# Two of the eight masked copies of the keys made by GpSimd in layers two and three

## The chip, the cores and the metric

The kernel runs as one program on one core of a Trainium2 chip. The metric is the device time of an execution in microseconds. The profile is one execution of its own, with the start and the end of every instruction on each engine: TensorE (PE, its weight loads PEld), VectorE (DVE), ScalarE (ACT), GpSimd (POOL) and SyncE (SP), which here only issues DMAs.

## The reference

The input x has 32 sequences of 32 tokens with 144 features, the condition c one row of 144 for each sequence. Four stages follow each other:

```
x = block_0(x, c)      # attention and MLP, both modulated by c; exact gelu
x = block_1(x, c)      # the same, with a layernorm of q and k in each head
x = x + (rotate(x @ U) - x @ U) @ U.T    # U from a QR, the rotation is expm of a matrix made from c
x = block_3(x, c)      # like block_0, with tanh gelu

# the attention of a block: 16 heads of 9 features, over the 32 tokens of a sequence
q, k, v = split(h @ W_qkv + b)
attn = softmax(einsum('thd,khd->hkt', q, k) * 9 ** -0.5)
out  = (attn @ v) @ W_proj + b
```

Everything is float32. The kernel calls the blocks 0, 1 and 2 "layers one, two and three" (its variable n is 0, 1, 2).

## The kernel before

The 1024 tokens lie in eight tiles of 128 (four sequences of 32 tokens each). Each layer first normalises and modulates x, projects q, k and v tile by tile, runs the attention, and then an MLP. Each engine has its own program, written out by hand in the order in which it issues. Between engines stand only semaphores: `wait_ge(s, v)` holds the engine, and everything behind it in its queue, until s has come to v.

Layer one does its attention in another way (by 16 keys of a head) and is not touched. Layers two and three run a loop over steps `st` of 0 to 11. Step st does the scores of tile st, the transposition of the probabilities of tile st - 1, the values of tile st - 2, the transposition of the output of tile st - 3, and the projection of tile st - 4.

The scores of a tile are 16 products. TensorE multiplies a block of 32 query columns by `kexp`, in which each group of 32 keys stands eight times over, one copy for each head of a half of the features (72 features, eight heads of nine). Copy j has all rows but the nine of head j set to zero. So `kexp` is made from the transposed keys `kT` (72 x 512 for a **pair** of tiles, p = 0 to 3) by eight masked copies of 72 x 512: in layer two `key * kscale[j] + kbias[j]`, in layer three `key * kmask[j]`. `kexp` has two buffers, used in turn by the pairs; `kT` has one.

Who does what for pair p:

- TensorE transposes q and k of the two tiles (`qk_transpose`, L626) in step 2p - 2.
- ScalarE, in `spread(p, 0)` (L1362), copies q to `qT`, waits until the copies of pair p - 1 are made from `kT` (`k_dve`, `k_act`), copies the keys to `kT` (L1375, semaphore `k_sb`) and makes masked copy 0. In the next step, `spread(p, 1)`, it makes copies 1 and 2 (`k_act`). In its queue `spread(p, 0)` stands behind the exponential of tile 2p - 3, and ahead of the exponential of tile 2p - 2.
- VectorE, in `spread_keys(p)` (L1060), makes copies 3 to 7 (L1069 or L1071, `k_dve`). In its queue they stand behind the row maximum (L1107) and the subtraction (L1111) of tile 2p - 2 and ahead of the normalisation (L1118, L1121) of tile 2p - 4 and the maximum of tile 2p - 1.
- TensorE's `scores(t)` (L639) of the tiles 2p and 2p + 1 wait for `q_sb`, `k_act` and `k_dve`.

GpSimd, in the attention of these layers, copies the values v of the first four tiles into the block form `vexp` (16 copies, L1547, semaphore `v_spread`) when their projections are there, then those of the other four tiles in the same way. After both it adds the gated outputs to x, tile by tile (L1478). The values of tiles 4 to 7 wait for the second batch. In layer two all eight projections are made ahead of the loop; in layer three those of tiles 4 to 7 are made inside the loop, in steps 0 to 3.

Of the kernel before, what the change touches and what calls it, by code (L numbers as in the profile page):

```python
# [9 lines left out]
ALU = mybir.AluOpType  # L10
# [4 lines left out]
SEQ, TOK, D = 32, 32, 144  # L15
T = SEQ * TOK // P
B = P // TOK
C = D // 2
# [40 lines left out]
def fused_blocks(nc, x_in, cond_t, ada_w, qkv_w, proj_w, fc1_w, fc2_w, qk_gb, rot_w, p_in, pt_in,  # L59
                 eye, head_mask, below, skew, pair_mask, out):  # L60
    with ExitStack() as ctx:
# [3 lines left out]
        def sem(name):  # L65
            return ctx.enter_context(nc.semaphore(name))
# [124 lines left out]
        qkv_ps, qkv_sb = sem("qkv_ps"), sem("qkv_sb")  # L191
        qk_xc, qk_sq, qk_ss, qk_rstd, qk_norm = (sem(s) for s in ("qk_xc", "qk_sq", "qk_ss", "qk_rstd", "qk_norm"))
        v_spread = sem("v_spread")
        qkT_ps, q_sb, k_sb, k_act, k_dve = sem("qkT_ps"), sem("q_sb"), sem("k_sb"), sem("k_act"), sem("k_dve")
        s_ps, max_done, sub_done, exp_done = sem("s_ps"), sem("max_done"), sem("sub_done"), sem("exp_done")
        pT_ps, pT_sb, o_ps, o_sb = sem("pT_ps"), sem("pT_sb"), sem("o_ps"), sem("o_sb")
        oT_ps, oT_sb, pr_ps, gated1, x_mid = sem("oT_ps"), sem("oT_sb"), sem("pr_ps"), sem("gated1"), sem("x_mid")
# [16 lines left out]
        cf = [1.0 / factorial(i) for i in range(9)]  # L214
        EX0, EX1 = (3, 4), (5, 6)
        K_ACT = 3

        def fc1_bank(h, m):
            return 3 + m if m < MC - 1 else 1 + h
# [76 lines left out]
        def _(pe):  # L296
# [232 lines left out]
            for n in range(NB):  # L529
# [100 lines left out]
                def scores(t):  # L630
                    p = t // 2
                    pe.wait_ge(q_sb, 4 * na + p + 1)
                    pe.wait_ge(k_act, 4 * na + p + 1)
                    pe.wait_ge(k_dve, 4 * na + p + 1)
                    if t >= 2:
                        pe.wait_ge(sub_done, T * n + t - 1)
                    for c in range(2):
                        for b in range(B):
                            mm = pe.matmul(ps[TOK * b:TOK * b + TOK, t % 2, c * 256:(c + 1) * 256],  # L639
                                           qT[0:C, c, t * P + b * TOK:t * P + (b + 1) * TOK],  # L640
                                           kexp[0:C, p % 2, c, (t % 2) * B + b, :, :],
                                           start=True, stop=True)
                    mm.then_inc(s_ps, 1)
# [150 lines left out]
        def _(v):  # L794
# [229 lines left out]
            for n in range(NB):  # L1024
# [35 lines left out]
                def spread_keys(p):  # L1060

                    v.wait_ge(k_sb, 4 * na + p + 1)
                    if na or p >= 2:
                        v.wait_ge(s_ps, T * n + 2 * p - 2)
                    for j in range(K_ACT, HC):
                        dst = kexp[0:C, p % 2, :, :, j, :]
                        src = kT[:].rearrange("p (c b t) -> p c b t", c=2, t=TOK)
                        if n == 1:
                            ins = v.tensor_scalar(dst, src, kscale[:, j:j + 1], kbias[:, j:j + 1], ALU.mult, ALU.add)  # L1069
                        else:  # L1070
                            ins = v.tensor_scalar(dst, src, kmask[:, j:j + 1], None, ALU.mult)  # L1071
                    ins.then_inc(k_dve, 1)
# [195 lines left out]
        def _(a):  # L1268
# [42 lines left out]
            for n in range(NB):  # L1311
# [50 lines left out]
                def spread(p, part):  # L1362

                    if part == 0:
                        a.wait_ge(qkT_ps, 4 * na + p + 1)
                        dst = qT[0:C, :, 2 * p * P:2 * (p + 1) * P]
                        src = ps[0:C, 4, :].rearrange("p (c t) -> p c t", c=2)
                        if n == 1:
                            a.activation(dst, src, ACT.Identity, bias=gb[:, 1:2], scale=gb[:, 0:1]).then_inc(q_sb, 1)
                        else:  # L1370
                            a.copy(dst, src).then_inc(q_sb, 1)  # L1371
                        if na or p:
                            a.wait_ge(k_dve, 4 * na + p)
                            a.wait_ge(k_act, 4 * na + p)
                        a.copy(kT[:], ps[0:C, 5, :]).then_inc(k_sb, 1)  # L1375
                        a.wait_ge(k_sb, 4 * na + p + 1)
                        if na or p >= 2:
                            a.wait_ge(s_ps, T * n + 2 * p - 2)
                    for j in (range(0, 1) if part == 0 else range(1, K_ACT)):
                        dst = kexp[0:C, p % 2, :, :, j, :]  # L1380
                        src = kT[:].rearrange("p (c b t) -> p c b t", c=2, t=TOK)
                        if n == 1:
                            ins = a.activation(dst, src, ACT.Identity, bias=kbias[:, j:j + 1], scale=kscale[:, j:j + 1])
                        else:
                            ins = a.activation(dst, src, ACT.Copy, scale=kmask[:, j:j + 1])
                    if part == 1:
                        ins.then_inc(k_act, 1)
# [72 lines left out]
        def _(g):  # L1460
# [36 lines left out]
            for n in range(NB):  # L1497
                if n == 0:
                    roots(CH_START)
                if n != 1:  # L1500
                    ln_rstd(2 * n, 0)
                ln_rstd(2 * n, 1)
                if n == 0:
                    def pad_values(t):

                        g.wait_ge(qkv_sb, t + 1)
                        if t >= 2:
                            g.wait_ge(v_heads, t - 1)
                        for i in range(2):
                            ins = g.tensor_scalar(vpad[:, t % 2, 0:DH * TOK].rearrange(  # L1510
                                "p (d w) -> p d w", w=TOK)[:, :, HEADS * i:HEADS * i + HEADS],
                                vraw[:, t, :].rearrange("p (k d) -> p d k", k=HEADS), m01[:, i:i + 1], None, ALU.mult)
                        ins.then_inc(v_padded, 1)

                    g.memset(vb[:], 0.0)
                    g.wait_ge(ld_const, 16 * 4)
                    for i in range(2):
                        for q in range(2):
                            ins = g.tensor_scalar(vpad[:, q, DH * TOK + HEADS * i:DH * TOK + HEADS * i + HEADS],
                                                  ident[:, 0:HEADS], 0.0, m01[:, i:i + 1], ALU.mult, ALU.add)  # L1520
                    link(ins)
                    roots(HT - 1)
                    for st in range(ATT0):
                        roots(1)
                        if 0 <= st - 2 < T:
                            pad_values(st - 2)
                        if 0 <= st - 6 < T:
                            add_delta(n, st - 6, gated1, x_mid)
                        roots(1)
                        if st == T + 3:  # L1530
                            g.wait_ge(x_mid, st - 5)
                            g.wait_ge(ada_ps, NB)
                            g.wait_ge(gseq_ps, NB)
                            link(g.memset(hT[R:P, MC - 1, :], 1.0))
                            ln_rstd(1, 0)
                for h in range(2 if n else 0):

                    g.wait_ge(qkv_sb, T * n + HT * (h + 1))
                    if n == 2:
                        g.wait_ge(o_ps, 2 * T)  # L1540
                    for b in range(B):
                        for q in range(G4):
                            src = qkv[TOK * b:TOK * b + TOK, HT * h:HT * h + HT, 2 * D:].rearrange(
                                "p t (g s d) -> p t g s d", g=4, s=G4)[:, :, :, q, :]
                            dst = vexp[TOK * q:TOK * q + TOK].rearrange(
                                "p (t b) g (s d) -> p t b g s d", b=B, s=G4)[:, HT * h:HT * h + HT, b, :, q, 0:DH]
                            link(g.tensor_copy(dst, src))  # L1547
                    g.sem_inc(v_spread, 1)
                for t in range(0 if n else T, T):
                    add_delta(n, t, gated1, x_mid)  # L1550
                    if t == HT:
                        ln_rstd(2 * n + 1, 0)
                ln_rstd(2 * n + 1, 1)
                if n == 0:
                    roots(2 + MC)
                    g.wait_ge(st_v, 16 * 2 * B)
                    for st in st_gates:
                        g.wait_ge(st, 16)
                    g.wait_ge(rstd_ready, 4)
                    link(g.memset(vexp[:], 0.0))  # L1560
                    for q in range(B):
                        link(g.memset(vexp[32 * q:32 * q + 32].rearrange(
                            "p s g (h d) -> p (s g) h d", h=G4)[:, :, q, DH:VW], 1.0))
                for t in range(T):
                    add_delta(n, t, gated2, x_end)
                    if n == 0:
                        roots(1)
                    if n == 0 and t == HT:
                        ln_rstd(2, 0)
# [80 lines left out]
```

## Time and profile before

| | us |
|---|---|
| median of 3 runs | 488.1 (484.09 to 492.44) |
| the profiled execution's own time | 491.04 |
| its span, from the first to the last instruction | 489.1 |
| TensorE, weight loads | 369.7, 254.7 busy |
| VectorE, ScalarE, GpSimd | 276.1, 117.6, 125.7 busy |

The span is the stretch that the trace covers. Busy time counts the instructions' durations, and an engine that is busy half the span can still be the one that the others wait for in some stretch. The attention loop of layer two lies at about 297 to 336 us of the span, that of layer three at about 404 to 452 us. The mean granted clock of TensorE was 0.783 of its full speed.

### The profile page before, as it was taken

To read this page: it belongs to the slowest core of one execution; us is meant where nothing else is said; L and a number is where in the kernel's file an instruction comes from. 1 tells how busy PE (TensorE), PEld (TensorE's weight loads), DVE (VectorE), ACT (ScalarE), POOL (GpSimd) and SP (SyncE) were. 2 spreads that over 40 slices of the span, in tenths; PEclk is the share of its full clock that TensorE was granted. 3 is DMA by queue.
4 is the path that set the end of the run, shared out by engine and by line. 5 is a ranking of instruction groups with operands and counts; after the bars stand their busy time and mean duration, and the time that the engine had idled before them with its cause. 6 is when DMAs were issued, how large, how long until landed. Compare 5 with 4: busy or idle time off the path is not lost.

```text
span 489.1 us, 12917 instructions
## 1 busy us (share of the span) xinstructions
PE 369.7 (76%) x5529; PEld 254.7 (52%) x5529; DVE 276.1 (56%) x922; ACT 117.6 (24%) x222; POOL 125.7 (26%) x234
## 2 busy tenths in 40 slices
PE   1485659794788898889489755875899479887786
PEld 1443337383677787779138323553376233455436
DVE  5435664348899975666842678766311534465421
ACT  1000000200120012222121048752223044553030
POOL 5321112012333332132323273012121231052103
PEclk9998665555585657779799885999899575889799
DMA  8800004729300000000000300000000000000001
GB/s 213 198 0 0 1 0 114 167 52 206 119 4 3 4 5 3 3 5 3 0 1 2 127 0 1 3 1 3 0 2 0 1 0 0 1 3 1 1 0 50
DMA packets 13272, 15.87 MB, mean 32 GB/s; under 512 B 5640, under 2 KB 11504, under 8 KB 12896
## 3 DMA queue, kind: packets, MB, share of 16 engines
q1 hardware_dynamic: 11932, 14.37, 11.8%
q10 hardware_dynamic: 1284, 0.68, 0.6%
q8 instruction: 44, 0.72, 0.6%
q14 instruction: 12, 0.10, 0.1%
HBM read 13.83 MB, written 1.22 MB: 31 GB/s over the span
## 4 chain that ended last, share of the span: by engine, by line
PE 56%; DVE 29%; issue 5%; DMA 4%; ACT 3%; POOL 2%; ACTq 0%; POOLq 0%; DVEq 0%
PE ps L737 6%; PE ps L419 5%; PE ps L551 5%; PE ps L783 5%; DMA x<-x_in_dram 4%; PE ps L557 3%; PE ps L639 3%; PE ps L321 3%; PE ps L315 3%; PE ps L330 2%; DVE probs L853 2%; PE ps L300 2%; PE ps L626 2%; PE ps L301 2%; DVE xn L989 2%
## 5 line engine op out<-in xcount | busy, mean ns | idle before, releaser
L1494 POOL TENSOR_TENSOR probs<-RD,dg 64x2 f32<-64x2 f32 x32 | 26.5, 829 | 150.2 <-DVE W L889 150.2
L1478 POOL TENSOR_TENSOR x<-x,delta 128x144 f32<-128x144 f32 x48 | 23.7, 494 | 117.3 <-DVE delta L1179 60.6
L315 PE MATMUL ps<-W,ident 64*64 64x66 f32 x128 | 19.5, 296 | 43.3 <-DVE W L889 41.1
L737 PE MATMUL ps<-xmT,w 128*128 128x512 f32 (+1 forms) x60 | 33.8, 701 | 17.2 <-DVE xmT L1022 17.2
L315 PEld LDWEIGHTS ps<-W,ident 64*64 64x64 f32 x128 | 14.4, 191 | 52.4 <-DVE W L889 45.2
L1547 POOL COPY vexp<-qkv 32x144 f32<-32x144 f32 x64 | 24.2, 378 | 47.7 <-ACT qkv L1352 44.0
L551 PE MATMUL ps<-wq,xmT 128*128 128x432 f32 x48 | 31.1, 781 | 6.1 <-issue 4.0
L851 DVE TENSOR_SCALAR probs<-ps 128x1 f32<-128x1 f32 (+1 forms) x32 | 5.0, 156 | 49.0 <-PE ps L330 47.6
L1393 ACT ACTIVATE probs<-probs 128x512 f32<-128x512 f32 (+1 forms) x24 | 13.5, 561 | 76.0 <-DVE probs L1111 76.0
L783 PEld LDWEIGHTS ps<-w,hT 128*128 128x128 f32 (+1 forms) x240 | 29.6, 190 | 2.3 <-issue 2.3
L783 PE MATMUL ps<-w,hT 128*128 128x144 f32 (+1 forms) x240 | 30.3, 287 | 0.0
L1179 DVE TENSOR_TENSOR delta<-ps,gates 128x144 f32<-128x144 f32 x24 | 7.3, 306 | 40.4 <-PE ps L783 40.4
L1455 ACT ACTIVATE hT<-ps 128x512 f32<-128x512 f32 (+1 forms) x30 | 15.6, 598 | 58.4 <-PE ps L743 58.4
L737 PEld LDWEIGHTS ps<-xmT,w 128*128 128x128 f32 (+1 forms) x60 | 11.4, 208 | 33.2 <-DVE xmT L1022 20.2
L1107 DVE TENSOR_REDUCE rowmax<-ps 128x16 f32<-128x512 f32 (+1 forms) x24 | 14.1, 586 | 21.1 <-PE ps L639 21.0
L639 PE MATMUL ps<-kexp,qT 72*32 72x256 f32 x256 | 21.6, 469 | 1.9 <-ACT qT L1371 1.4
L551 PEld LDWEIGHTS ps<-wq,xmT 128*128 128x128 f32 x48 | 11.2, 262 | 17.9 <-issue 17.1
L989 DVE TENSOR_SCALAR xn<-x,mv,rstd 128x144 f32<-128x144 f32 x48 | 15.2, 379 | 8.7 <-POOL rstd L1484 8.7
L626 PE MATMUL ps<-ident,qkv 128*72 128x128 f32 x64 | 11.8, 347 | 10.3 <-DVE qkv L1096 5.2
L321 PE MATMUL ps<-W,ident 128*64 128x66 f32 (+3 forms) x128 | 19.2, 290 | 0.0
L1352 ACT COPY qkv<-ps 128x432 f32<-128x432 f32 x16 | 7.7, 519 | 43.2 <-PE ps L557 43.2
L557 PE MATMUL ps<-wq,xm_rem 32*128 32x432 f32 x48 | 18.1, 718 | 0.0
(205 smaller groups left out, 807.1 us busy)
## 6 DMA issues: line engine op xcount, KB each, us to landing
gates<-gate_scratch SPq DMA_DIRECT2D x12, 288.0 KB, 6.3
w<-fc_w_dram SPq DMA_DIRECT2D x3, 576.0 KB, 5.6
hT<-ada_w_dram SPq DMA_DIRECT2D x3, 540.0 KB, 5.0
wq<-qkv_w_dram SPq DMA_DIRECT2D x3, 432.0 KB, 6.6
gates<-rot_w_dram SPq DMA_DIRECT2D x1, 1280.0 KB, 12.9
w<-fc_w_dram SPq DMA_DIRECT2D x3, 360.0 KB, 6.0
EF<-rot_w_dram SPq DMA_DIRECT2D x1, 640.0 KB, 14.9
EG<-rot_w_dram SPq DMA_DIRECT2D x1, 640.0 KB, 18.2
```

Source lines behind the costliest of these rows:

```text
L315: mm = pe.matmul(ps[0:R, 7, ROW2 * i:ROW2 * i + R + 2], ident[0:R, k + i:k + i + 1].to_broadcast([R, R]), W[0:R, k:k + R + 2], start=True, ...
L321: mm = pe.matmul(ps[R:P, 7, ROW2 * i:ROW2 * i + n], ident[:, at:at + 1].to_broadcast([P, R]), W[:, k:k + n], start=True, stop=True)
L419: mm = pe.matmul(ps[row, banks[m // 8], (m % 8) * R:(m % 8 + 1) * R], lhs(row, m), rhs(row, m), start=True, stop=True)
L551: pe.matmul(ps[:, QKV_BANK[n][t], 0:QKV], xmT[:, 0, t * P:(t + 1) * P], wq[:, s, 0, :], start=True, stop=False)
L557: pe.matmul(ps[:, QKV_BANK[n][t], 0:QKV], xm_rem[row, t // HT, :], wq[row, s, 1, :], start=False, stop=True).then_inc(qkv_ps, 1)
L639: mm = pe.matmul(ps[TOK * b:TOK * b + TOK, t % 2, c * 256:(c + 1) * 256], qT[0:C, c, t * P + b * TOK:t * P + (b + 1) * TOK], kexp[0:C, p % ...
L737: pe.matmul(ps[0:rows, fc1_bank(h, m), :], w1[:, s, 0, m * P:m * P + rows], xmT[:, 0, HTOK * h:HTOK * (h + 1)], start=True, stop=False)
L783: mm = pe.matmul(ps[:, FC2_BANK[t % 2], 0:D], hT[0:rows, m, t * P:(t + 1) * P], w2[0:rows, s, m, :], start=m == 0, stop=m == MC - 1)
L989: ins = v.tensor_scalar(xn[:, t, :], x[:, t, :], mv[:, t, 0:1], rstd[:, t:t + 1], ALU.subtract, ALU.mult)
L1478: g.tensor_tensor(x[:, t, :], x[:, t, :], delta[:, t % 4, :], ALU.add).then_inc(done, 1)
L1494: link(g.tensor_tensor(isd[:, pair], RD[0:R, pair], dg[0:R, 2:3].to_broadcast([R, 2]), ALU.pow))
L1547: link(g.tensor_copy(dst, src))
```

## The change

In layers two and three, for the pairs 1, 2 and 3, the copies 6 and 7 of `kexp` are made by GpSimd. VectorE makes three instead of five; for pair 0 it makes all five as before. GpSimd makes the copies of pairs 1 and 2 between its two batches of value copies, and those of pair 3 after the second batch. TensorE's scores wait for one more semaphore, `k_pool`, and so does ScalarE ahead of its copy to `kT`.

```diff
         K_ACT = 3
+        K_POOL = 2
@@ TensorE, scores(t)
                     pe.wait_ge(k_dve, 4 * na + p + 1)
+                    if na or p:
+                        pe.wait_ge(k_pool, 3 * na + p)
@@ VectorE, spread_keys(p)
-                    for j in range(K_ACT, HC):
+                    for j in range(K_ACT, HC - (K_POOL if p else 0)):
@@ ScalarE, spread(p, 0)
                             a.wait_ge(k_act, 4 * na + p)
+                            if 3 * na + p > 1:
+                                a.wait_ge(k_pool, 3 * na + max(p - 1, 0))
                         a.copy(kT[:], ps[0:C, 5, :]).then_inc(k_sb, 1)
@@ GpSimd
+                def spread_keys(p):
+                    g.wait_ge(k_sb, 4 * na + p + 1)
+                    g.wait_ge(s_ps, T * n + max(2 * p - 2, 0))
+                    for j in range(HC - K_POOL, HC):
+                        dst = kexp[0:C, p % 2, :, :, j, :]
+                        src = kT[:].rearrange("p (c b t) -> p c b t", c=2, t=TOK)
+                        if n == 1:
+                            ins = g.tensor_scalar(dst, src, kscale[:, j:j + 1], kbias[:, j:j + 1], ALU.mult, ALU.add)
+                        else:
+                            ins = g.tensor_scalar(dst, src, kmask[:, j:j + 1], None, ALU.mult)
+                    ins.then_inc(k_pool, 1)
+
                 for h in range(2 if n else 0):
@@ after the value copies of half h
                     g.sem_inc(v_spread, 1)
+                    if h == 0:
+                        spread_keys(1)
+                        spread_keys(2)
+                    else:
+                        spread_keys(3)
```

## Rows read from the trace of the kernel before

**Rows 1.** The page: busy time, share and instructions; chain that ended last, by engine.
```profile
PE 369.7 (76%) x5529; PEld 254.7 (52%) x5529; DVE 276.1 (56%) x922; ACT 117.6 (24%) x222; POOL 125.7 (26%) x234
...
PE 56%; DVE 29%; issue 5%; DMA 4%; ACT 3%; POOL 2%; ACTq 0%; POOLq 0%; DVEq 0%
```

**Rows 2.** Chain of waits in order of time: start us, us, what.
```profile
309.91 2.36 DVE kexp L1069 x5
...
317.70 2.08 DVE kexp L1069 x4
...
432.14 1.88 DVE kexp L1071 x4
```

**Rows 3.** Waits in 399 to 446 us: us in total, times, longest.
```profile
DVE rowmax L1107 <- PE ps L639: 16.3, 6, 8.0
```

**Rows 4.** VectorE timeline, layer two: start us, us, instruction.
```profile
290.05 1.38 DVE L1096 TENSOR_TENSOR qkv<-qkv,qk_rs 128x1152 f32<-128x1152 f32 x1
...
303.51 2.36 DVE L1069 TENSOR_SCALAR kexp<-kT,kscale,kbias 72x512 f32<-72x512 f32 x5
```

**Rows 5.** VectorE timeline, layer three.
```profile
407.30 2.06 DVE L1071 TENSOR_SCALAR kexp<-kT,kmask 72x512 f32<-72x512 f32 x5
...
425.25 0.69 DVE L1111 TENSOR_TENSOR probs<-ps,rowmax 128x512 f32<-128x512 f32 x1
...
431.61 2.41 DVE L1071 TENSOR_SCALAR kexp<-kT,kmask 72x512 f32<-72x512 f32 x5
```

**Rows 6.** Instructions of one line: duration ns min/median/max, first and last start.
```profile
L1510 POOL TENSOR_SCALAR kexp<-qkv,m x16: 766/782/859, 80.0 to 184.6; 128x144 f32<-128x144 f32 x16
...
L1495 POOL TENSOR_TENSOR probs<-probs,ident x32: 188/190/654, 10.3 to 229.1; 64x2 f32<-64x2 f32 x32
...
L1478 POOL TENSOR_TENSOR x<-x,delta x48: 481/490/718, 147.6 to 485.8; 128x144 f32<-128x144 f32 x48
...
L1547 POOL COPY vexp<-qkv x2: 314/812/1310, 290.3 to 291.7; 32x144 f32<-32x144 f32 x2
...
L1069 DVE TENSOR_SCALAR kexp<-kT,kscale,kbias x5: 532/533/714, 317.2 to 319.3; 72x512 f32<-72x512 f32 x5
```

**Rows 7.** GpSimd's groups by form: busy us, mean ns, idle before.
```profile
L1519 POOL TENSOR_SCALAR kexp<-ident,m 128x16 f32<-128x16 f32 x4 | 1.1, 288 | 0.0
...
L1474 POOL TENSOR_SCALAR dg<-half_neg 64x1 f32<-64x1 f32 x1 | 0.2, 240 | 0.3 <-POOL kexp L1471 0.3
```

**Rows 8.** GpSimd and VectorE timelines, 0 to 8 us.
```profile
1.45 5.22 POOL L1471 MEMSET kexp<- 128x6144 f32 x1 [0.15 <-POOL wp L1469]
...
4.55 2.16 DVE L1030 COPY W<-ident 64x64 f32<-64x64 f32 x1
```

**Rows 9.** GpSimd timeline, layers two and three.
```profile
289.91 8.54 POOL L1547 COPY vexp<-qkv 32x144 f32<-32x144 f32 x16 [0.76 <-ACT qkv L1352]
...
399.24 6.24 POOL L1547 COPY vexp<-qkv 32x144 f32<-32x144 f32 x16 [14.57 <-ACT qkv L1352]
...
427.93 6.25 POOL L1547 COPY vexp<-qkv 32x144 f32<-32x144 f32 x16 [22.46 <-ACT qkv L1352]
```

**Rows 10.** ScalarE timeline, layers two and three.
```profile
300.46 0.57 ACT L1375 COPY kT<-ps 72x512 f32<-72x512 f32 x1
...
308.43 0.57 ACT L1375 COPY kT<-ps 72x512 f32<-72x512 f32 x1
...
419.31 0.58 ACT L1375 COPY kT<-ps 72x512 f32<-72x512 f32 x1
...
427.76 0.64 ACT L1393 ACTIVATE probs<-probs 128x512 f32<-128x512 f32 x1
```

**Rows 11.** TensorE timeline: the scores of tile 6, layers two and three.
```profile
322.29 1.07 PE L639 MATMUL ps<-kexp,qT 72*32 72x256 f32 x16
...
436.52 1.07 PE L639 MATMUL ps<-kexp,qT 72*32 72x256 f32 x16
```

**Rows 12.** Busy time in a stretch, with PEclk, DMA share and GB/s.
```profile
300.00:307.00 7.00, 3.63 (x24) 2.20 (x16) 6.90 (x11) 5.63 (x8) 0.00 (x0) 0.50 0.00 1
```

More of the change, by code:

```diff
@@ L193, in fused_blocks @@
         v_spread = sem("v_spread")
-        qkT_ps, q_sb, k_sb, k_act, k_dve = sem("qkT_ps"), sem("q_sb"), sem("k_sb"), sem("k_act"), sem("k_dve")
+        qkT_ps, q_sb, k_sb, k_act, k_dve, k_pool = (sem(s) for s in ("qkT_ps", "q_sb", "k_sb", "k_act", "k_dve", "k_pool"))
         s_ps, max_done, sub_done, exp_done = sem("s_ps"), sem("max_done"), sem("sub_done"), sem("exp_done")
@@ L1535, in _ @@
                             ln_rstd(1, 0)
+                na = n - 1
+                def spread_keys(p):
[9 more added lines that the diff above has]
+                    ins.then_inc(k_pool, 1)
                 for h in range(2 if n else 0):
```

## The prediction

> **What bounds the kernel now.** I began with the page: TensorE is busy 76% of the span, VectorE 56%, GpSimd 26%, and of the chain that ended last VectorE carries 29% and GpSimd 2% [rows 1]. So GpSimd has room on average, but the change touches only the attention loops of layers two and three, some 35 and 50 us, and must be read there. The chain of waits of those loops [rows 2] shows where the spreading of the keys sits on the path. The five VectorE copies of a pair of tiles stand on it three times: 2.36 us for pair 2 of layer two, 2.08 us for its pair 3, 1.88 us for pair 3 of layer three. For the other three changed pairs it is off the path. In layer two pair 1 runs while TensorE transposes, and in layer three pairs 1 and 2 run while TensorE still makes the projections of the later tiles, and the next row maximum waits for TensorE (up to 8.0 us [rows 3]).
>
> **What is removed.** Five copies take 2.36 us in layer two, 0.47 us each, so two fewer give 0.9 us; in layer three they take 2.06 us alone and 2.41 us when GpSimd runs beside them, which gives 0.8 and 0.9 us [rows 4, 5]. Counted for the three pairs on the path that is 3 x 0.9 = 2.7 us, the most this change can bring: 0.55%.
>
> **What GpSimd's copy costs.** No row has this operation at 72x512 on GpSimd, so I bound it. The nearest in kind is its TENSOR_SCALAR at L1510, 766 to 859 ns for 144 elements, median 782; with the 16-element one at L1519, 288 ns, the slope is (782 - 288) / 128 = 3.9 ns an element, which makes 2.2 us for 512. L1519 against L1474 (one element, 240 ns) gives 3.2 ns, so 1.9 us. The plain copy of L1547 takes 314 ns for 144 where it is not disturbed; above the 190 ns of a two-element operation at L1495 that is 0.85 ns an element, 0.63 us for 512, the low end. The addition at L1478 lies between: (490 - 190) / 142 = 2.1 ns, 1.3 us [rows 6, 7]. I take 2.0 us, midway between the two TENSOR_SCALAR slopes, and keep 0.63 and 2.2 us as ends. A pair of copies is 4.0 us, against 0.9 us on VectorE.
> L1510 reads its source with a step of nine elements, and the copy here reads consecutive ones. The Trainium skill (GPSIMD Engine Reference, section on performance pitfalls) says that a step of over 8 bytes costs about half as much again per element; by that the copy would be nearer 1.45 us and the whole sum about +1 us instead of +5.5. The small L1519, whose source is consecutive, speaks only weakly for it, since its slope is 3.2 against 3.9.
>
> **The two engines block each other.** This is the term that speaks most against the change. A VectorE copy of 64x64, an eighth of what a masked copy handles, took 2.16 us from 4.55 to 6.71, while a GpSimd memset ran from 1.45 to 6.67 [rows 8]: it ended when the memset did. The other way round, a GpSimd value copy at 290.3 took 1310 ns against 314 for its neighbour, beside VectorE's 1.38 us multiplication of two SBUF operands at 290.05 [rows 4, 6]. And the very copies in question: one of pair 3 in layer two took 714 ns instead of 533, beside the first of GpSimd's additions, the longest of which took 718 instead of 490 [rows 6]. So I let VectorE's masked copy and GpSimd's exclude each other for a whole instruction. The Trainium skill (SBUF — State Buffer, section Who interferes with whom) calls the shared port pair an exclusive lock that the later one waits for in full; by that the trace agrees, with 2.16 us for that small copy. What it means here: GpSimd's 2.0 us stand against 0.47 us, so each of its copies can hold VectorE for four of VectorE's own.
>
> **Layer two, pair by pair** [rows 4, 9, 10, 11]. *Pair 1*: kT is ready at 300.46 + 0.57 = 301.0. GpSimd has been idle since 298.5, but VectorE's multiplication keeps it out until 302.3. Its first copy ends at 304.3; VectorE arrives at 303.5, gets its first copy in by 304.6, then waits for the second GpSimd copy (to 306.6) and ends at 307.4 instead of 303.51 + 2.36 = 305.9: +1.5. The subtraction of tile 1 and the exponential move with it (+1.6), and kT of pair 2, which ScalarE makes after that exponential, comes at 310.6 instead of 309.0. *Pair 2*: both engines start at 310.6, three short and two long copies in turn: 3 x 0.46 + 2 x 2.0 = 5.4, end 316.0 instead of 312.3: +3.7. GpSimd ends its part at about 315.3. *The values*: GpSimd's second batch of 16 value copies, done by 298.5 before, stood behind nothing; now it is queued behind the waits for pairs 1 and 2. It takes 6.3 us (its time in layer three) and 0.5 for sharing, so it ends at 322.1; tile 4's values come after tile 6's scores in TensorE's order, so that is met. *Pair 3* is queued behind that: 322.1 + 4.0 = 326.1, and the scores of tile 6 stood at 322.29. That is +3.8 us on TensorE. VectorE's own lateness by then is 3.7 - 0.9 = 2.8, so the wait for GpSimd comes last.
> **Layer three** [rows 5, 9, 10, 11]. Pair 1: GpSimd is busy with values to 405.5, then copies to about 409.8; VectorE ends by 411.3, when its next maximum was released anyway. Pair 2: from kT at 419.9 to 424.2; VectorE ends about 1 us late, before an exponential that had 1.8 us to spare (its input was ready at 425.9, it ran at 427.76). Both cost nothing, by the cover of the projections. Pair 3: VectorE saves 0.9. But GpSimd starts the second value batch at 427.93, ends it at 434.2 and only then copies, to 438.2; the scores of tile 6 stood at 436.52. So +1.7 and the saving is swallowed.
> **The rest.** The residual additions of GpSimd are queued behind pair 3, so the first waits until 326.1; its buffer is one of four and is wanted again by the gating of tile 4, four steps of the loop after the first: nothing. ScalarE's new wait ahead of kT asks for GpSimd's copies of the pair before, done at 306.6 and 315.3 when kT of pairs 2 and 3 comes at 310.6 and after 319: nothing. No DMA is issued by the moved steps, and SyncE's queue waits for nothing in these loops.
> **Sum**: +3.8 + 1.7 = +5.5 us on the profiled execution: its own time of 491.04 (span 489.1) becomes 496.5. That execution lies 2.9 us above the median of the runs, so against 488.1 the forecast is **493.6 us**. At 2.2 us a copy the same steps give +5.0 and +2.1, thus 495.2; at 0.63 us see below.
>
> **Rivals.**
> *GpSimd's copy is cheap* (0.63 us, the plain copy's rate). Pair 2 then is done before VectorE comes, the values end near 316, pair 3 near 317, and all three path savings are kept: -2.7, 485.4 us. For it: L1547. Against: three TENSOR_SCALAR rows at four times that rate. Chance 0.15.
> *The middle* (1.3 to 1.45 us): pair 2 costs 0.7 to 1.4 more, pair 3 saves 0.9, the scores of tile 6 come at their old time in both layers give or take 0.6: -1 to +1.5, about 488.5. For it: L1478's rate. The Trainium skill's rule on the step, weighed above, would land here too. It is the point at which the change decides: the values batch plus two copies fit in between kT of pair 2 and tile 6 only if a copy is under about 1.3 us. Chance 0.25.
> *No blocking at this shape* with 2.0 us: kT of pair 2 comes 0.9 earlier at 308.1, GpSimd 308.1 to 312.1, values to 318.4, pair 3 to 322.4, +0.1; layer three +1.7: 489.9 us. Against it stand the disturbed copies [rows 6, 8]. Chance 0.07.
> *TensorE's clock falls too*, the case that would be slower beyond the measure. The granted clock was 0.50, the lower level of 1.2 GHz, in 300 to 307, where TensorE had 3.63 us of work in 7 us [rows 12]. With waits of 3.8 and 1.7 us at tile 6 its work is thinned in the same way. If each fall puts some 5 us of products at half speed, and about half of the 5 us lost lies on the path, that is 2.5 us, twice: 498.6 us. It depends on the size of the waits: at a copy of 1.3 us there are none. Chance 0.10.
> That the change does nothing can be excluded: the copies are plainly taken from VectorE.
>
> **The numbers.** The forecast's chain holds 0.43 of the chance. A measurement of this kernel tells 2% (9.8 us) from no change. Deltas reach from -2.7 to +10.5, and the three runs before already spread over 484.1 to 492.4. The range goes from 485.4 less a little to 499: 485 to 499. The forecast's own is 490 to 497. Slower by over 2% needs 497.9: the clock case and the upper edge of the forecast, 0.12. Faster by over 2% no case reaches; 0.03 for the spread. Within 2%: 0.85.
>
> **What would show it.** GpSimd TENSOR_SCALAR 72x512 at about 2.0 us, twelve of them; VectorE's spread of pair 2 in layer two at 5 us or more for three copies, some near 2 us each; TensorE's scores of tile 6 released by GpSimd's kexp; the second value batch of layer two starting near 315. It is wrong if GpSimd's copies are near 1 us, if VectorE's three stay at 1.4 us beside them, or if tile 6 is not held.

## The result: 493.2 us, where 493.6 was forecast

The changed kernel took 493.18 us (median of four runs, 492.01 to 494.73); the kernel before 489.63 us (four runs). The ratio is 1.0116, with a 95% interval of 1.0059 to 1.0174: slower, by less than 2%. A second comparison, ten runs against 25, gave 1.0014 (0.9955 to 1.0073), but these ratios use fast runs alone, within 1.5% of the fastest of the same kernel, and that left out four of the ten runs of the changed kernel (493.65 to 498.5) and one of the 25 before (497.0). With all runs the medians are 490.11 and 488.98, the means 491.8 and 488.5. So the change costs something between nothing and 1.7%, and no version tried is shown to gain. The number agrees with the forecast. The working behind it does not, as this part shows.

The page of the changed kernel, engines, TensorE's granted clock in 40 slices, and the chain that ended last:

```profile
PE 369.5 (75%) x5529; PEld 253.5 (52%) x5529; DVE 272.3 (56%) x910; ACT 117.5 (24%) x222; POOL 138.2 (28%) x246
...
PEclk9997665555695657879799875997999575589899
...
PE 57%; DVE 27%; issue 5%; DMA 4%; ACT 3%; POOL 2%; ACTq 0%; POOLq 0%; DVEq 0%
```

Against [rows 1] VectorE is 3.8 us less busy, with twelve instructions fewer, and GpSimd 12.5 us more, with twelve more. GpSimd's new instructions, all of them (duration ns min/median/max), and then when they ran:

```profile
L1550 POOL TENSOR_SCALAR kexp<-kT,kscale,kbias x6: 755/843/1765, 299.4 to 315.7; 72x512 f32<-72x512 f32 x6
...
L1552 POOL TENSOR_SCALAR kexp<-kT,kmask x6: 1559/1559/1813, 402.7 to 438.2; 72x512 f32<-72x512 f32 x6
```

```profile
299.44 2.52 POOL L1550 TENSOR_SCALAR kexp<-kT,kscale,kbias 72x512 f32<-72x512 f32 x2 [11.97 <-ACT kT L1380]
306.81 1.51 POOL L1550 TENSOR_SCALAR kexp<-kT,kscale,kbias 72x512 f32<-72x512 f32 x2 [4.85 <-ACT kT L1380]
308.27 6.23 POOL L1566 COPY vexp<-qkv 32x144 f32<-32x144 f32 x16
314.77 1.83 POOL L1550 TENSOR_SCALAR kexp<-kT,kscale,kbias 72x512 f32<-72x512 f32 x2 [0.27 <-POOL vexp L1566]
...
436.64 3.10 POOL L1552 TENSOR_SCALAR kexp<-kT,kmask 72x512 f32<-72x512 f32 x2 [0.26 <-PE ps L642]
```

A copy takes 0.75 us in layer two and 1.56 us in layer three where nothing disturbs it. The very first takes 1.77 us: it starts at 299.44, beside VectorE's multiplication L1099 of two SBUF operands, which runs from 299.20 to 300.56. In layer two pair 3 is ready at 316.6, well before tile 6 asks. That multiplication, then VectorE's three copies of each pair of layer two, then of each pair of layer three (start us, us):

```profile
299.20 1.36 DVE L1099 TENSOR_TENSOR qkv<-qkv,qk_rs 128x1152 f32<-128x1152 f32 x1
...
301.80 1.45 DVE L1072 TENSOR_SCALAR kexp<-kT,kscale,kbias 72x512 f32<-72x512 f32 x3
308.09 1.45 DVE L1072 TENSOR_SCALAR kexp<-kT,kscale,kbias 72x512 f32<-72x512 f32 x3
314.52 2.37 DVE L1072 TENSOR_SCALAR kexp<-kT,kscale,kbias 72x512 f32<-72x512 f32 x3
...
404.38 1.99 DVE L1074 TENSOR_SCALAR kexp<-kT,kmask 72x512 f32<-72x512 f32 x3
...
419.13 1.69 DVE L1074 TENSOR_SCALAR kexp<-kT,kmask 72x512 f32<-72x512 f32 x3
...
434.83 1.38 DVE L1074 TENSOR_SCALAR kexp<-kT,kmask 72x512 f32<-72x512 f32 x3
```

Pairs 1 and 2 of layer two give the whole 0.9 us ([rows 4] had 2.36): GpSimd has nearly finished its two copies when VectorE comes to its own, and the two run side by side for some 0.2 us only. Pair 3 gives only 0.2 us, since there the two engines meet. In layer three pair 1 meets GpSimd's longer copies and gives 0.07 us ([rows 5] had 2.06), pair 2 gives 0.4 (2.06 before as well), and pair 3, made before GpSimd comes to its part, gives the whole 1.0 ([rows 5] had 2.41). TensorE, tile 6 of layer two, the transposes ahead of its MLP, and tiles 3, 4, 5 and 6 of layer three:

```profile
319.38 1.07 PE L642 MATMUL ps<-kexp,qT 72*32 72x256 f32 x16
...
333.34 1.06 PE L479 MATMUL ps<-ident,xn 128*128 128x128 f32 x4
...
422.73 1.93 PE L642 MATMUL ps<-kexp,qT 72*32 72x256 f32 x16
...
432.12 1.09 PE L642 MATMUL ps<-kexp,qT 72*32 72x256 f32 x16
...
435.38 1.07 PE L642 MATMUL ps<-kexp,qT 72*32 72x256 f32 x16
...
440.00 1.07 PE L642 MATMUL ps<-kexp,qT 72*32 72x256 f32 x16 [1.22 <-POOL kexp L1552]
```

Tile 6 of layer two comes 2.9 us earlier than in [rows 11], 1.7 of which it had before tile 0; tile 6 of layer three comes 3.5 us later. In between TensorE's clock is the difference: 16 score products take 1.93 us at the clock's lower level of 1.2 GHz and 1.07 us at the upper one of 2.4, and tile 3 is still at 1.93. The only wait of TensorE for GpSimd's copies is 1.22 us long.

To compare kernels the table divides every trace at the same instructions: L2a is from the scores of tile 0 to those of tile 6 in layer two, L2b from there to the first product of its MLP, Rot from the transposes of the rotation to tile 0 of layer three, L3a and L3b as in layer two, and End the rest. (The MLP of layer two, between L2b and Rot, takes 27.0 to 27.1 us in all of them, in `lock_only` 27.6.) A row is one profiled execution.

```
GpSimd's copies            L2a    L2b    Rot    L3a    L3b    End    tile 0 of layer two at
before                    24.98  19.15  35.45  32.55  21.78  30.80   297.3
b_again  (before)         24.83  19.12  35.43  32.48  21.77  30.87   291.5
the change                23.78  20.70  33.92  38.95  19.13  30.97   295.6
a_again  (the change)     23.77  20.70  33.95  38.93  19.12  30.98   293.2
l2_only                   23.80  20.73  35.54  25.50  21.72  30.80   289.5
l2_again (as l2_only)     23.85  20.68  33.97  38.79  19.12  31.02   295.2
l3_only                   24.84  19.14  35.43  33.59  23.00  30.98   291.3
pairs12                   24.19  20.69  33.92  38.77  19.16  30.95   296.9
two_ops                   23.79  20.72  33.99  37.69  20.70  31.01   291.5
lock_only (none, dummies) 25.42  21.20  35.44  38.19  19.15  30.98   295.8
delay1   (none)           24.89  19.11  34.36  38.78  19.11  31.01   292.3
delay2   (none)           25.06  19.10  38.52  38.31  19.14  31.00   292.6
a_delay  (the change)     23.88  20.70  38.50  33.59  22.98  30.95   296.3
slow4                     26.36  21.87  33.93  38.76  19.14  30.99   289.8
```

### The profile page after: what moved, and what is told of

Its sections match the earlier page's. It is cut to its first block, busy times and chain, and to the rows that moved or that the text cites. A ratio compares the mean times of both kernels' runs of the same rounds, so it can differ in the third digit from the quotient of the medians.

```text
span 490.1 us, 12925 instructions
## 1 busy us (share of the span) xinstructions
PE 369.5 (75%) x5529; PEld 253.5 (52%) x5529; DVE 272.3 (56%) x910; ACT 117.5 (24%) x222; POOL 138.2 (28%) x246
## 3 DMA queue, kind: packets, MB, share of 16 engines
HBM read 13.83 MB, written 1.22 MB: 31 GB/s over the span
## 4 chain that ended last, share of the span: by engine, by line
PE 57%; DVE 27%; issue 5%; DMA 4%; ACT 3%; POOL 2%; ACTq 0%; POOLq 0%; DVEq 0%
PE ps L740 6%; PE ps L420 6%; PE ps L552 5%; PE ps L786 5%; DMA x<-x_in_dram 4%; PE ps L642 3%; PE ps L558 3%; PE ps L322 3%; PE ps L316 2%; PE ps L331 2%; DVE probs L856 2%; PE ps L627 2%; PE ps L301 2%; PE ps L302 2%; DVE xn L992 2%
## 5 line engine op out<-in xcount | busy, mean ns | idle before, releaser
L316 PEld LDWEIGHTS ps<-W,ident 64*64 64x64 f32 x128 | 13.9, 184 | 51.8 <-DVE W L892 45.4
L1566 POOL COPY vexp<-qkv 32x144 f32<-32x144 f32 x64 | 21.7, 339 | 32.6 <-ACT qkv L1355 28.9
L627 PE MATMUL ps<-ident,qkv 128*72 128x128 f32 x64 | 13.5, 383 | 9.9 <-DVE qkv L1099 5.1
## 6 DMA issues: line engine op xcount, KB each, us to landing
EG<-rot_w_dram SPq DMA_DIRECT2D x1, 640.0 KB, 19.1
```

What stands on the lines that cost most here:

```text
L316: mm = pe.matmul(ps[0:R, 7, ROW2 * i:ROW2 * i + R + 2], ident[0:R, k + i:k + i + 1].to_broadcast([R, R]), W[0:R, k:k + R + 2], start=True, ...
L627: mm = pe.transpose(ps[0:C, 4 + i, (2 * c + j) * P:(2 * c + j + 1) * P], qkv[:, 2 * p + j, i * D + c * C:i * D + (c + 1) * C], ident[:, :])
```

## Experiments

My theory after the result: GpSimd's work itself is nearly free (it gains in layer two and costs a little in layer three), and the loss comes from TensorE's clock, which rises and falls at other moments. The rivals: the change's own waits hold the clock down; the pattern in the profile was the chance of one execution; and, from the forecast, the queue and the blocking cost what I worked out.

**b_again, a_again: both kernels once more.** No edit.

> The kernel before, unchanged, for a second profile. In the first profile TensorE's granted clock in layer three rose to its upper level at about 420 us, 16 us after the scores of tile 0; in the changed kernel's it rose only at about 432, 31 us after. If that late rise comes from the change, this run shows the rise again within 18 us of tile 0's scores, and tile 0 to tile 6 take 32.5 us. If it differs between executions of one kernel, this profile may show something between 32.5 and 38 us, and the layer's time says little about the change.

> The changed kernel, unchanged, for a second profile. If the change itself holds the clock down: 38.9 us again from the scores of tile 0 to those of tile 6 in layer three, TensorE at half clock to about 30 us after tile 0, and about 1.01 of the kernel before. If the clock's rise is a matter of the execution: a different length, 34 us with an early rise (32.5 - 0.9 + 1.2 to 2 for the wait at tile 6), and the same layer two as before: scores of tile 6 about 20.2 us after the start of the second L1099-line multiplication, against 21.4.

Measured: the stretches repeat to 0.15 us. In layer three the clock rises 16 us after tile 0 in both profiles of the kernel before (the "early rise") and 31 us after tile 0 in both of the changed kernel (the "late rise"). The second times gave ratios of 1.0019 (the same kernel against itself) and 1.0014. From tile 0 of layer two on, the kernel before took 191.8 and 191.6 us, the changed one 194.5 and 194.5: +2.8 us, 0.6%. So the pattern is not a chance of one execution. Every run has its granted clock on record, a mean over its whole span. On average over the runs it is 0.780 to 0.784 in the runs of the kernel before and 0.780 in l3_only, but 0.773 and 0.775 in the four and ten runs of the change, 0.776 in the 14 of l2_only and l2_again and 0.772 in the four of two_ops. So the kernels with GpSimd's copies in layer two do get a lower clock on average. It is no fixed pattern, since single runs overlap (0.772 to 0.790 in the 25 runs before, 0.763 to 0.791 in a_again). Layers two and three came some 6 us earlier in b_again than in the first profile and kept its pattern, so the place in the span alone does not decide it. What varies between executions of one kernel lies before layer two: its tile 0 comes anywhere from 289.5 to 297.3. Much of that is the arrival of x, which VectorE's first statistics wait for; here in a_again, and after it in l2_only (VectorE timeline: start us, us, instruction):

```profile
17.67 0.94 DVE L981 BATCH_NORM_STATS2 bn<-x 128x6 f32<-128x144 f32 x4 [2.48 <-DMA x<-x_in_dram]
```

```profile
15.44 0.94 DVE L989 BATCH_NORM_STATS2 bn<-x 128x6 f32<-128x144 f32 x4 [0.25 <-DMA x<-x_in_dram]
```

In the first profiles these statistics start at 20.1 (before) and 21.0 us (the change).

**l2_only, l3_only, l2_again: one layer at a time.**

```diff
+        def on_pool(n, p):
+            return n in PL and p in PP     # PL = (1,) or (2,), PP = (1, 2, 3)
-                    for j in range(K_ACT, HC - (K_POOL if p else 0)):
+                    for j in range(K_ACT, HC - (K_POOL if on_pool(n, p) else 0)):
```

> GpSimd makes its copies only in layer two. In the profile of the change they took 0.75 us each there and layer two got 1.2 us shorter, so by the theory that all loss comes from layer three: 0.3% faster than the kernel before (0.997). By my forecast's working (2.0 us a copy, tile 6 of layer two held by 3.8 us): 1.008. If the shift of layer three in time is enough to move the clock's rise there: slower by about 1%, with layer three's stretch at 38 us.

> GpSimd makes its copies only in layer three (1.56 us each in the changed kernel's profile). By the theory of waits alone: tile 6 held by 1.2 us and 0.9 us of saving kept before it, so +0.5 us, 1.001. By the theory that the longer VectorE and GpSimd copies of layer three hold TensorE's clock at its lower level for longer: the stretch from tile 0 to tile 6 takes 38 to 39 us and the ratio is 1.012 or more, as the layer-two gain is missing.

> The kernel with GpSimd's copies in layer two alone, a second time. Its first profile had layer three at the upper clock from tile 0 on, 47.2 us from tile 0 to the MLP against 54.3 for the same instructions in the kernel before. If that comes with this kernel's timing: 47.2 us again and a ratio of about 0.985. If it was that one execution's luck: a stretch of 54 or 58 us and a ratio between 0.99 and 1.01. Layer two, from tile 0 to tile 6, in both cases 23.8 us.

Measured: layer two gains in each, L2a 23.80 and 23.85 against 24.83 to 25.06 without GpSimd. The profile of l2_only had a span of 474.7 us, because layer three ran at the upper clock from tile 0 on; its other runs took 485 to 494, so no ratio is given for it. l2_again has the late rise with the same instructions (span 489.7, ratio 1.0013, 0.9968 to 1.0058). Tile 0 and tile 3 of layer three, l2_only first, then tile 3 in l2_again:

```profile
396.68 1.07 PE L650 MATMUL ps<-kexp,qT 72*32 72x256 f32 x16 [1.49 <-ACT qT L1382]
...
409.01 1.07 PE L650 MATMUL ps<-kexp,qT 72*32 72x256 f32 x16
```

```profile
422.43 1.93 PE L650 MATMUL ps<-kexp,qT 72*32 72x256 f32 x16
```

So here it was luck of the execution, and layer three, whose code is that of the kernel before, had 47.2 us once and 57.9 the other time. None of the outcomes expected for l2_only came in its profile; l2_again has the 38 us that one of them named, at a ratio of 1.0013 and not 1.01. l3_only, ratio 1.0015 (0.9968 to 1.0062), kept the early rise of the kernel before up to tile 5. At tile 6 it waited for GpSimd and was then at the lower level, and still was at tile 7:

```profile
417.12 1.07 PE L650 MATMUL ps<-kexp,qT 72*32 72x256 f32 x16
...
431.42 1.93 PE L650 MATMUL ps<-kexp,qT 72*32 72x256 f32 x16 [1.96 <-POOL kexp L1562]
...
436.66 1.94 PE L650 MATMUL ps<-kexp,qT 72*32 72x256 f32 x16
```

L3a and L3b are 56.6 together against 54.3: +2.3 us. The fall itself is not the wait's doing. The kernel before falls at the same moment, 33.5 us after tile 0, with no such wait; there it is short, and tile 7 (440.89) is back at 1.09 us. The four transposes behind tile 6 in the kernel before, 1.06 us where the upper level takes 0.60:

```profile
438.63 1.06 PE L650 MATMUL ps<-ident,probs 128*128 128x128 f32 x4
```

What l3_only has more is the length: 9.9 us at the lower level, from 431.4 to 441.3, against 3.4 us in the kernel before, from 437.6 to 441.0. Whether the wait made it longer was not tested.

**delay1, delay2, a_delay: the clock without the change.**

```diff
                         v.wait_ge(d_ps, t + 1)
+                        if t == 0:
+                            for i in range(3):          # delay1: range(1)
+                                link(v.memset(dly[:], 0.0))
```

> The kernel before with 1.6 us of delay put in ahead of layer three (three VectorE memsets of a dead buffer before the first update of x after the rotation), nothing else changed. If TensorE's clock in layer three follows what that layer does, its stretch stays at 54.3 us from the scores of tile 0 to the first product of the MLP, clock rising 16 us after tile 0, and the whole is 1.6 us longer. If the clock follows when the work comes, a delay alone can move the rise: a stretch of 47 or 58 us, as the kernels with GpSimd in layer two alone (47.2) or in both layers (58.1) had.

> The kernel before with one memset (0.65 us) of delay ahead of layer three instead of three. If the clock follows the moment at which the work comes, as the longer delay suggested, a small shift is either without effect on the clock (54.3 us from tile 0 to the MLP, the whole 0.65 us longer) or gives one of the other stretches, 47 or 57.5 us; if it grows with the delay, 55.4 us, a third of the longer delay's effect.

> The changed kernel with the 2 us of delay ahead of layer three that the kernel before got in an earlier run (where its layer three went from 54.3 to 57.5 us, TensorE's clock rising at 31 instead of 19 us after tile 0). If the change's own work holds the clock down in layer three, nothing but the 2 us changes: 38.9 us from tile 0 to tile 6. If only the moment decides, another moment gives another clock: the stretch may move by several us either way, and staying at 38.9 is one of three outcomes seen so far (25.5, 32.5, 38.9).

Measured: a memset takes 0.48 us, and one of them holds the first update of x back by 0.5 us, three by 1.8 us, not the 0.65 and 1.6 us of the expectations. The profile of the kernel before with one memset has the late rise. Rot, L3a and L3b together take 92.25 us instead of 89.7, +2.6 us for 0.5 us of delay. Tile 3 of layer three, delay1 and then b_again:

```profile
419.37 1.93 PE L640 MATMUL ps<-kexp,qT 72*32 72x256 f32 x16
```

```profile
417.28 1.07 PE L639 MATMUL ps<-kexp,qT 72*32 72x256 f32 x16
```

The three memsets (1.8 us) cost 6.3 us in the same sum. In the changed kernel the same delay brings the early rise back (a_delay: tile 3 at 1.07 us), and L3a and L3b are then those of l3_only to 0.02 us. So either kernel can have either pattern, and neither the change's copies nor its waits are needed for the late rise. That a shift in time is what moves it is the reading that fits best. The kernel before and l3_only, whose work is alike up to layer three, have the early rise in three profiles of three, and the two delayed ones have the late one. But delay1, delay2 and a_delay were profiled once each, and l2_only shows that the pattern can change by itself. Tile 3 and tile 6 of layer three in a_delay:

```profile
425.75 1.07 PE L643 MATMUL ps<-kexp,qT 72*32 72x256 f32 x16
...
440.07 1.93 PE L643 MATMUL ps<-kexp,qT 72*32 72x256 f32 x16 [1.96 <-POOL kexp L1556]
```

**two_ops: the price of the form.**

```diff
-                            ins = g.tensor_scalar(dst, src, kmask[:, j:j + 1], None, ALU.mult)
+                            ins = g.tensor_scalar(dst, src, kmask[:, j:j + 1], kzero[:, j:j + 1], ALU.mult, ALU.add)
```

> As the change, but GpSimd's copies of layer three have the form of layer two: key * kmask + 0 with two pointer operands instead of key * kmask alone. If the form sets the price (0.75 us a copy in layer two, 1.56 us in layer three of the changed kernel): 0.75 us in layer three too, its pair 3 is ready before tile 6 asks, no wait of TensorE for GpSimd, and 1.2 us or more less between the scores of tiles 0 and 6 wherever TensorE's clock is alike. If something else of layer three sets it, such as the state of the clock or the other engines' work: 1.56 us again. If the long stay at the lower clock there comes from GpSimd's long copies, the stretch falls from 38.9 to about 31.6 us; if it comes from when the layer starts, it may stay at 38 or fall to 25.

Measured: 0.75 us a copy, with the operation added. The wait at tile 6 is gone, and from tile 5 to tile 6 of layer three go 3.34 us against 4.62 in the changed kernel and 4.46 in l2_again, all at the upper clock:

```profile
432.73 1.51 POOL L1554 TENSOR_SCALAR kexp<-kT,kmask,kzero 72x512 f32<-72x512 f32 x2 [0.27 <-PE ps L643]
```

But L3b has 1.6 us more, as the clock falls once more there, and the time is that of the others: 1.0031 (0.9975 to 1.0088). This version has the most direct gain, and it is not shown to beat the kernel before.

**pairs12: without pair 3.** `PP = (1, 2)` in both layers.

> Pair 3 goes back to VectorE in both layers; GpSimd keeps pairs 1 and 2. By the theory of the wait at tile 6: the 1.2 us wait of TensorE for GpSimd in layer three is gone; the price is 0.9 us of VectorE's time back on the path, so at a like clock layer three changes by -0.3 us against the changed kernel, and layer two by about +0.4 (its pair 3 took 2.37 us for three copies and would take 2.5 for five). By my forecast's theory (wait at tile 6 the main loss) layer three gains 1.7 us.

Measured (one run, 493.5 us): L2a 24.19, +0.4, as expected; L3a 38.77 against 38.95, -0.2, where -0.3 was expected. The wait at tile 6 of layer three was worth 0.2 us net of VectorE's saving, not 1.7, at the late rise that both have.

**lock_only: the blocking by itself.** VectorE makes all five copies. GpSimd makes two masked copies of a dead buffer for each pair, and a few more forms in the last MLP.

```diff
+                def dummies(p):
+                    g.wait_ge(k_sb, 4 * (n - 1) + p + 1)
+                    for i in range(2):
...
+                            link(g.tensor_scalar(dst, src, kscale[:, i:i + 1], kbias[:, i:i + 1], ALU.mult, ALU.add))
```

> The kernel before with VectorE making all five copies, and GpSimd making for each of pairs 1 to 3 two masked copies of a dead buffer into another at the same moment (after k_sb), for which nobody waits; behind the second value batch in layer three, GpSimd also runs some copies alone, to price their forms. This isolates the blocking. If the engines exclude each other for a whole instruction: VectorE's five copies of pair 2 in layer two take 2.4 us plus what of 1.5 us overlaps, 3 to 3.9 us, those of pair 1 in layer three 2.1 us plus 1 to 2.5 us. If they do not at this shape, 2.4 and 2.1 us as before. Alone, GpSimd's copies: 0.75 us with two pointer operands and 1.56 with one, if the form sets the price; the 144-element one 0.5 us with a step of one against 0.78 with a step of nine if the step does.

Measured (one run, 495.6 us): five copies of VectorE took 2.65 and 2.83 us in layer two (pairs 2 and 3), where 2.36 is undisturbed, and 2.83 us in pair 1 of layer three, where [rows 5] had 2.06. There GpSimd's two copies ran for 3.77 us, the second of them beside the first four of VectorE's:

```profile
407.19 3.77 POOL L1546 TENSOR_SCALAR EF<-EG,kmask 72x512 f32<-72x512 f32 x2 [0.22 <-POOL vexp L1560]
```

```profile
408.80 2.83 DVE L1073 TENSOR_SCALAR kexp<-kT,kmask 72x512 f32<-72x512 f32 x5
```

```profile
L1073 DVE TENSOR_SCALAR kexp<-kT,kmask x5: 465/473/908, 408.8 to 411.2; 72x512 f32<-72x512 f32 x5
```

Median 473 ns as when alone, longest 908; one of 472 ns, started at 410.0, ran from end to end inside GpSimd's second copy (408.9 to 411.0). That one of GpSimd's took 2.10 us instead of 1.56. So the engines do disturb each other, by some 0.3 to 0.5 us where two copies meet, and do not shut each other out for the whole of a copy.

lock_only shows one more thing: no engine waits for its dummies, and yet the clock rises late in layer three (L3a 38.19), and L2b is 2.1 us longer than before, with TensorE at the lower level from 333.3 to 346.8. So these patterns of the clock do not need a wait of TensorE for GpSimd.

The prices of GpSimd's forms in the last MLP: with two pointer operands, with one, 144 elements with a step of one and with a step of nine, and a plain copy:

```profile
L1587 POOL TENSOR_SCALAR EF<-EG,kscale,kbias x2: 760/782/804, 465.5 to 466.4; 72x512 f32<-72x512 f32 x2
...
L1589 POOL TENSOR_SCALAR EF<-EG,kmask x2: 1553/1585/1617, 467.3 to 469.0; 72x512 f32<-72x512 f32 x2
...
L1592 POOL TENSOR_SCALAR EF<-EG,m x2: 655/1031/1407, 470.6 to 471.4; 128x144 f32<-128x144 f32 x2
...
L1594 POOL TENSOR_SCALAR EF<-EG,m x2: 777/778/778, 472.9 to 473.7; 128x144 f32<-128x144 f32 x2
...
L1596 POOL COPY EF<-EG x2: 606/606/607, 474.6 to 475.3; 72x512 f32<-72x512 f32 x2
```

**slow4: my forecast's price, made real.** As l2_only, with GpSimd's work drawn out to 3.9 us a pair.

```diff
+                            if j == HC - 1:
+                                link(g.tensor_scalar(dst, src, kscale[:, j:j + 1], kbias[:, j:j + 1], ALU.mult, ALU.add))
+                            ins = g.tensor_scalar(dst, src, kscale[:, j:j + 1], None, ALU.mult)
```

> GpSimd copies in layer two alone, made slow on purpose: copy 6 is its one-operand form (1.56 us), copy 7 is made once in full (0.75 us) and then again in the one-operand form, 3.9 us a pair, the price that the forecast assumed (these copies lack the bias). It tests the forecast's working apart from its price. By that working tile 6 of layer two is held 3.8 us later than before: 28.7 us from tile 0 to tile 6, VectorE's three copies of pair 2 at 5 us or more, and TensorE's wait there released by GpSimd. If the queue and the blocking were misjudged too: 24 to 26 us.

Measured (one run, 489.7 us): L2a 26.36, 1.4 us over the kernel before and not 3.8, a little above the 24 to 26 expected for a misjudged queue and blocking, though TensorE does wait 2.8 us for GpSimd at tile 6. The queue behaves as forecast: 14.9 us from GpSimd's start on pair 2 to its end of pair 3 (301.0 to 315.9), where I had 310.6 to 326.1, 15.5. The blocking does not behave so: VectorE's three copies of pair 2 take 1.75 us, not 5.4, so nothing is late before the queue begins.

```profile
302.46 1.75 DVE L1080 TENSOR_SCALAR kexp<-kT,kscale,kbias 72x512 f32<-72x512 f32 x3
```

```profile
316.18 1.07 PE L650 MATMUL ps<-kexp,qT 72*32 72x256 f32 x16 [2.83 <-POOL kexp L1562]
```

## Why the forecast's number held and its working did not

- **What VectorE saves** (3 x 0.9 us): right for pair 2 of layer two (1.45 for 2.36 us) and for pair 3 of layer three (1.38 for 2.41), where the wait for GpSimd swallowed it, as forecast. Pair 3 of layer two saved 0.2, as its copies met GpSimd's. L2a fell by 1.1 us.
- **GpSimd's price** (2.0 us a copy): wrong. The masked copy of layer two takes 0.75 us, near the low end that I had given 0.15; that of layer three, with one operation fewer, takes 1.56 us. The slope came from L1510 and L1519, of which one reads with a step and the other is tiny. In lock_only a copy of 144 elements took 777 ns with a step of nine and 655 ns with a step of one (the other sample with a step of one, 1407 ns, ran beside VectorE), 19% more for the step. The Trainium skill (GPSIMD Engine Reference, section on performance pitfalls) puts a step of over 8 bytes at about half as much again per element. The trace agrees in the direction and shows less. The estimate of 1.45 us that the prediction drew from this rule was near the 1.56 us of layer three and twice the 0.75 us of layer two: the larger factor is the form, one operation with one pointer operand against two with two.
- **The blocking for a whole instruction**: wrong for the masked copies. I took it from a VectorE copy that lasted 2.16 us beside a memset [rows 8], and this was a memset and no masked copy. Between masked copies it is 0.3 to 0.5 us a meeting (lock_only). The +1.5 and +3.7 us for pairs 1 and 2 of layer two never came: at 0.75 us a copy the engines hardly met there, and at the forecast's own price VectorE's three copies took 1.75 us and not 5.4 (slow4). The Trainium skill (SBUF — State Buffer, section Who interferes with whom) says that when VectorE works in a mode that takes the shared port pair, whichever comes later is blocked for the whole instruction of the other. These traces do not show that for the masked copies, and which mode they ran in no row says. For VectorE's multiplication of two SBUF operands the forecast had it right that GpSimd is kept out: its first copy took 1.77 instead of 0.75 us beside it.
- **The queue in layer two** (+3.8 us at tile 6): the order of the work was right, and at the assumed price its length too (14.9 us against 15.5, slow4). At the true price pair 3 was ready 2.8 us before tile 6, and the term became -1.1.
- **Layer three** (+1.7 us): mis-sized. Pairs 1 and 2 cost nothing, as forecast. TensorE did wait for pair 3, 1.2 us, but of the 58 us from tile 0 to the MLP the change adds 0.2 (58.08 against 57.91 in l2_again at a like clock). At an early rise it adds 2.3 (l3_only), with a longer stay at the lower level behind tile 6.
- **The clock**: given a chance of 0.10, it carries the whole loss. From tile 0 of layer two on: L2a -1.1, L2b +1.6, the stretch from the rotation to the MLP of layer three +2.3, and 0.1 at the end make the +2.8 us of the profiles. In layer three the late rise lengthens L3a by 6.4 us and gives back 2.6 in L3b and 1.5 in Rot. L2b is 20.7 in seven of the eight traces with GpSimd's copies in layer two, 21.9 in slow4, 21.2 with the dummies, and 19.1 in all five with neither; in the changed kernel the transposes ahead of the MLP run at the lower level (1.06 us for four, against 0.62). Why the clock falls there is open. It does so whether tile 6 comes earlier after tile 0 than before (by 1.1 or 0.7 us) or later (by 0.5 or 1.4), so a shift in one direction does not explain it, and no delay was put in ahead of L2b to part the moment from the work. For layer three a delay alone went with the late rise. My mechanism for this rival was wrong: I had waits of TensorE that thin its work, 2.5 us at each tile 6. In layer two of the changed kernel there is no such wait; lock_only has both patterns without one; and the fall behind tile 6 of layer three is in the kernel before as well.
- **The rival of the cheap copy** (-2.7 us, chance 0.15) had the price of layer two nearly right and the gain too high: 1.1 us came in L2a, and in layer three, at 1.56 us a copy, nothing at a like clock.

So the sum was +5.5 where the profiles say +2.8 and the runs +3.5 (493.18 against 489.63). The time came within 0.4 us by luck: terms of the wrong size and place stood where the clock's loss should have been, and the base moved too, as the median of the kernel before was 488.1 in three runs and 489.6 in four.

## What to carry to other kernels

Work moved to an idle engine gave its full saving where the two engines' copies did not meet, and little where they did (0.2 us of 0.9). Measure the moved instruction once, in its exact form, before working with it: here the form made a factor of two. When TensorE's clock changes levels within a stage, a change of 1 us can come with another pattern of the clock that costs more than it saves; in one profile 0.5 us of pure delay came with 2.6 us. Compare such kernels stretch by stretch at a like clock, and take a second profile before reading a difference of 1%.

## What the hardware did that I had not expected

- GpSimd's TENSOR_SCALAR of 72x512 takes 1.56 us with one operation and one pointer operand, and 0.75 us with a multiplication and an addition and two.
- TensorE's granted clock stays at its lower level through 13.9 us of work in 15 us, in the kernel before from 404 to 419 us, and through 29.9 us of work in 31 us in the changed kernel (401.1 to 432.1). With 0.5 us of delay the rise came 15 us later after tile 0 (31 instead of 16). What decides the moment I leave open.
- GpSimd's masked copy and VectorE's slow each other by 0.3 to 0.5 us where they meet; VectorE's multiplication of two SBUF operands held GpSimd's copy up by 1.0 us.
- With identical instructions in layer three the stretch from tile 0 to the MLP took 47.2, 54.3 or 57.5 to 57.9 us.
